# Two-layer attention kernel: the residual, the statistics and the next layer's weight split are moved tile by tile into the last group of the first layer

**Profiler page.** One profiled execution on the slowest core, in us unless ns is written; L12 is line 12 of the kernel. 1 busy time (PEld: TensorE's weight loads), 2 busy tenths in 40 slices (PEclk: granted clock), 3 DMA queues, 4 the chain that ended last, 5 costly groups with the idle time before them and its releaser, 6 DMA issues.

```text
span 3538.3 us, 57311 instructions
## 1 busy us (share of the span) xinstructions
PE 3333.5 (94%) x21024; PEld 2760.0 (78%) x21024; DVE 2297.2 (65%) x4837; ACT 2363.0 (67%) x4354; POOL 1256.0 (35%) x1431
## 2 busy tenths in 40 slices
PE   5899999999999997999879999999999999979998
PEld 3799999999999996744358999999999999966443
DVE  4666656666665676788456666666666656767883
ACT  2577777777777784177626777777777777823774
POOL 2543343434334321333225343433334342132431
PEclk8999999999999998799979999999999999987999
DMA  4211110111111010000022110111111110100001
GB/s 161 72 31 39 28 43 19 46 28 39 35 32 40 22 63 33 13 16 16 23 92 77 26 43 25 46 31 31 38 29 41 30 40 22 57 33 14 16 16 45
DMA packets 75959, 137.01 MB, mean 39 GB/s; under 512 B 14274, under 2 KB 14788, under 8 KB 75172
## 3 DMA queue, kind: packets, MB, share of 16 engines
q1 hardware_dynamic: 73316, 128.11, 13.0%
q10 hardware_dynamic: 2368, 5.24, 0.4%
HBM read 76.29 MB, written 9.83 MB: 24 GB/s over the span
## 4 chain that ended last, share of the span: by engine, by line
PE 83%; DVE 5%; ACT 5%; issue 3%; POOL 2%; DMA 1%; POOLq 0%; DVEq 0%; SPq 0%; ACTq 0%
PE psum L233 20%; PE psum L235 20%; PE psum L234 20%; PE psum L884 11%; PE psum L1036 4%; PE psum L1014 3%; ACT p L1320 3%; PE psum L995 2%; PE psum L1005 1%; PE psum L1049 1%; DVE nm L1661 1%; DVE junk L1658 1%; DVE xn L1491 0%; DMA pr_x<-in_x 0%; POOL k_st L652 0%
## 5 line engine op out<-in xcount | busy, mean ns | idle before, releaser
L1526 DVE TENSOR_TENSOR pT_lo<-psum,pT_hi 128x512 fp32r<-128x512 f32 (+1 forms) x1024 | 591.6, 619 | 484.4 <-ACT pT_hi L1242 477.4
L1234 ACT ACTIVATE probs<-probs,stat 128x896 f32<-128x896 f32 x512 | 535.7, 1046 | 203.6 <-DVE stat L1518 202.5
L1228 ACT ACTIVATE probs<-psum,stat 128x896 f32<-128x896 f32 x512 | 518.5, 1013 | 101.1 <-DVE stat L1512 100.8
L1512 DVE TENSOR_REDUCE stat<-psum 128x1 f32<-128x896 f32 x512 | 558.9, 1092 | 17.6
L1242 ACT ACTIVATE pT_hi<-psum 128x512 fp32r<-128x512 f32 (+1 forms) x1024 | 500.1, 544 | 65.5 <-PE psum L884 60.3
L233 PE MATMUL psum<-pT_hi,v_lo 128*128 128x256 f32 x1792 | 499.4, 279 | 7.6 <-issue 7.6
L235 PE MATMUL psum<-pT_hi,v_hi 128*128 128x256 f32 x1792 | 499.4, 279 | 0.0
L234 PE MATMUL psum<-pT_lo,v_hi 128*128 128x256 f32 x1792 | 498.1, 278 | 0.0
L884 PE MATMUL psum<-ident,probs 128*128 128x128 f32 x3584 | 475.4, 273 | 0.2
L605 POOL TENSOR_TENSOR qT_lo<-q_f,qT_hi 128x512 fp32r<-128x512 f32 x128 | 166.3, 1299 | 855.2 <-ACT qT_hi L1159 855.2
L233 PE MATMUL psum<-kT_hi,qT_lo 128*128 128x512 f32 (+1 forms) x1024 | 416.6, 407 | 13.3 <-ACT probs L1228 4.8
(11 more groups left out here) (228 smaller groups left out, 6909.2 us busy)
## 6 DMA issues: line engine op xcount, KB each, us to landing
swp<-raw SPq DMA_DIRECT2D x320, 128.0 KB, 2.4
w_st<-in_wq SPq DMA_DIRECT2D x64, 256.0 KB, 2.7
w_st<-in_wo SPq DMA_DIRECT2D x64, 256.0 KB, 2.7
pr_x<-in_x SPq DMA_DIRECT2D x1, 4096.0 KB, 14.0
xn<-in_x ACTq DMA_DIRECT2D x2, 2048.0 KB, 9.3
w_st<-in_wk SPq DMA_DIRECT2D x16, 256.0 KB, 2.6
w_st<-in_wv SPq DMA_DIRECT2D x16, 256.0 KB, 2.6
g_scratch<-xn SPq DMA_DIRECT2D x2, 2048.0 KB, 7.4
```

The costliest lines, as they stand in the source:

```text
L1228: act.activation(probs[:, t % 3, :], psum[:, 2 * (t % 2):2 * (t % 2) + 2, :] .rearrange("p a n -> p (a n)")[:, 0:KEYS], ACT.Exp, bias=stat ...
L1234: act.activation(probs[:, t % 3, :], probs[:, t % 3, :], ACT.Copy, scale=stat[:, 2, t % 4:t % 4 + 1])\
L1512: dve.tensor_reduce(stat[:, 0, t % 4:t % 4 + 1], psum[:, 2 * (t % 2):2 * (t % 2) + 2, :] .rearrange("p a n -> p (a n)")[:, 0:KEYS], AX.X, ...
L1526: dve.tensor_tensor(pT_lo[dst], psum[:, TA + k, 0:n * P].rearrange("p (k n) -> p k n", k=n), pT_hi[dst].bitcast(F), ALU.subtract).then_inc ...
```

**Starting point.**

| what | value |
|---|---|
| time, median of 3 (lowest to highest) | 3542.34 us (3541.32 to 3545.69) |
| the profiled execution | 3540.04 us, span 3538.3 us |
| TensorE busy | 3333.5 us, 94% of the span |
| VectorE / ScalarE / GpSimd busy | 65% / 67% / 35% |
| chain that ended last | TensorE 83%, VectorE 5%, ScalarE 5%, issue 3%, GpSimd 2% |
| line 1577 (first step of the residual) | 4 times, at 1377.7 us first and at 3131.8 us last |
| line 1584, statistics of four tiles | 2.47 us |
| line 1250 / 1532, `oT_hi` / `oT_lo` at the end of the last group | 0.38 us / 0.42 us |

**Task.**

```python
# B, S, E = 2, 1024, 512
x = L0_attn_hidden_states
xn = _layernorm(x)
s = _L0_attn_ref(xn, ...)        # 32 heads, 8 kv heads, D 128, keys with |i - j| < 128 masked
g = _silu(_L0_ffn_ref(xn, ...))
x = x + s * g                    # residual of the first layer
xn = _layernorm(x)               # mean, variance, (x - m) / sqrt(v + eps)
s = _L1_attn_ref(xn, ...)        # 32 heads, 8 kv heads, D 16, causal
g = _silu(_L1_ffn_ref(xn, ...))
x = x + s * g
return x
```

**Modification.** GpSimd computes the residual of tiles 0 to 6 (`residual`) and both parts of the second layer's weights in eight pieces (`w1_split`) while the last group runs. VectorE computes each tile's statistics (`stats1`) and normalizes tiles 0 to 5 in steps of the last group and of the steps after it; tiles 6 and 7 follow after the loop. `x_s` and `g_s` lie where `xT_hi` and `xT_lo` lay, the weights where the first layer's tables and staging buffers lay, and `w1_lo` where `w1_f` lies. The factor 0.5 is put into the evacuation of V. `gx_loaded` and `xx_loaded` count two transfers each. The semaphore `bias_loaded` is new.

```diff
--- before.py
+++ after.py
@@ -70,9 +70,16 @@
         with xts:
             xT_hi = sbuf(xts, "xT_hi", [P, EC, S], R)
             xT_lo = sbuf(xts, "xT_lo", [P, EC, S], R)
+        xgs = ExitStack()
+        with xgs:
+            x_s = sbuf(xgs, "x_s", [P, NT - 1, E])
+            g_s = sbuf(xgs, "g_s", [P, NT - 1, E])
         p1 = sbuf(ctx, "p1", [P, 3, GQ, 512])
         sumT = sbuf(ctx, "sumT", [P, 2, S])
         acc = sbuf(ctx, "acc", [P, NT, E])
+        st1 = sbuf(ctx, "st1", [P, NT, 6])
+        mv1 = sbuf(ctx, "mv1", [P, NT, 2])
+        rs1 = sbuf(ctx, "rs1", [P, NT])
         psum = ctx.enter_context(nc.psum_tensor("psum", [P, 8, 512], F))
         g0_dram = nc.dram_tensor("g0_scratch", [B * S, E], F, kind="Internal").ap()
         sums_dram = nc.dram_tensor("sums_scratch", [B, KV1 // 2, 2 * GQ, S], F, kind="Internal").ap()
@@ -159,26 +166,15 @@
         with phd:
 
 
-            q1 = sbuf(phd, "q1", [P, NT, E])
-            gx = sbuf(phd, "gx", [P, NT, E])
-            k1 = sbuf(phd, "k1", [P, NT, KV1 * D1])
-            bias_b = sbuf(phd, "bias_b", [P, E])
-            q_st = sbuf(phd, "q_st", [P, 2, NT, GQ, HS], R)
-            k_st = sbuf(phd, "k_st", [P, 2, NT, 2, HS], R)
-            v_st = sbuf(phd, "v_st", [P, NT, KV1, VS])
-            ctxT = sbuf(phd, "ctxT", [P, EC, S])
             phc = ExitStack()
             with phc:
-                w1_f = sbuf(phc, "w1_f", [P, EC, W1N + E])
                 w1_hi = sbuf(phc, "w1_hi", [P, EC, W1N + E], R)
+                phf = ExitStack()
+                with phf:
+                    w1_f = sbuf(phf, "w1_f", [P, EC, W1N + E])
                 w1_lo = sbuf(phc, "w1_lo", [P, EC, W1N + E], R)
-                st1 = sbuf(phc, "st1", [P, NT, 6])
-                mv1 = sbuf(phc, "mv1", [P, NT, 2])
-                rs1 = sbuf(phc, "rs1", [P, NT])
-                ra = sbuf(phc, "ra", [P, QK1])
-                rb = sbuf(phc, "rb", [P, QK1])
-                g_lin = sbuf(phc, "g_lin", [P, 2, E])
-                g_exp = sbuf(phc, "g_exp", [P, 2, E])
+                x_last = sbuf(phc, "x_last", [P, E])
+                g_last = sbuf(phc, "g_last", [P, E])
             kT1 = sbuf(phd, "kT1", [P, 3, S], R)
             wo1 = sbuf(phd, "wo1", [P, EC, E])
             y_sb = sbuf(phd, "y_sb", [P, 2, E])
@@ -189,6 +185,18 @@
             rc1 = sbuf(phd, "rc1", [P, 2 * GQ * S // P])
             junk = sbuf(phd, "junk", [P, 4, 512], BF)
             o_st = sbuf(phd, "o_st", [P, 2, 512])
+            gx = sbuf(phd, "gx", [P, NT, E])
+            q1 = sbuf(phd, "q1", [P, NT, E])
+            k1 = sbuf(phd, "k1", [P, NT, KV1 * D1])
+            bias_b = sbuf(phd, "bias_b", [P, E])
+            q_st = sbuf(phd, "q_st", [P, 2, NT, GQ, HS], R)
+            k_st = sbuf(phd, "k_st", [P, 2, NT, 2, HS], R)
+            v_st = sbuf(phd, "v_st", [P, NT, KV1, VS])
+            ctxT = sbuf(phd, "ctxT", [P, EC, S])
+            ra = sbuf(phd, "ra", [P, QK1])
+            rb = sbuf(phd, "rb", [P, QK1])
+            g_lin = sbuf(phd, "g_lin", [P, 2, E])
+            g_exp = sbuf(phd, "g_exp", [P, 2, E])
 
 
         s = {n: sem(n) for n in (
@@ -332,6 +340,9 @@
             return None
 
         LAST = GQ * (NU - 1) + 10
+        W1_STEP = (W1N + E) // 2
+        STATS_AT = {NS - 12: 0, NS - 11: 1, NS - 10: 2, NS - 7: 3, NS - 4: 4, NS: 5, NS + 4: 6}
+        XN_AT = {NS + 1: (0, 1), NS + 2: (2, 3), NS + 3: (4,), NS + 5: (5,)}
 
 
 
@@ -484,16 +495,20 @@
 
 
                 sp.wait_ge(s["q_ready"], NQ * (b + 1))
-                sp.dma_start(q1[:], xb).then_inc(s["xx_loaded"], 16)
+                sp.wait_ge(s["k_ready"], 2 * KV0 * (b + 1))
+                sp.wait_ge(s["w_ready"], NI * (b + 1))
                 sp.wait_ge(s["g0_stored"], 16 * (b + 1))
-                sp.dma_start(gx[:], g0b).then_inc(s["gx_loaded"], 16)
-                sp.wait_ge(s["oproj_evac"], NU * (b + 1))
+                sp.dma_start(g_s[:], g0b[:, 0:NT - 1, :]).then_inc(s["gx_loaded"], 16)
+                sp.dma_start(x_s[:], xb[:, 0:NT - 1, :]).then_inc(s["xx_loaded"], 16)
                 for h in range(2):
                     cs = slice(2 * h, 2 * h + 2)
                     sp.dma_start(w1_f[:, cs, 0:W1N], a["w_qkv1"][:, cs, :]).then_inc(s[f"w1_loaded{h}"], 16)
                     sp.dma_start(w1_f[:, cs, W1N:], weff_dram.rearrange("p (c e) -> p c e", c=EC)[:, cs, :])\
                         .then_inc(s[f"w1_loaded{h}"], 16)
-                sp.dma_start(bias_b[:], a["bias1"].partition_broadcast(P)[:, 0, :]).then_inc(s["w1_loaded1"], 16)
+                sp.dma_start(g_last[:], g0b[:, NT - 1, :]).then_inc(s["gx_loaded"], 16)
+                sp.dma_start(x_last[:], xb[:, NT - 1, :]).then_inc(s["xx_loaded"], 16)
+                sp.wait_ge(s["oproj_evac"], NU * (b + 1))
+                sp.dma_start(bias_b[:], a["bias1"].partition_broadcast(P)[:, 0, :]).then_inc(s["bias_loaded"], 16)
 
                 def store(t):
 
@@ -627,16 +642,48 @@
                         rope(LUMP_AT[t - 1])
 
 
-                for h in range(2):
-                    pool.wait_ge(s["x1_stats"], 2 * b + h + 1)
-                    pool.tensor_tensor(rs1[:, 4 * h:4 * h + 4], rs1[:, 4 * h:4 * h + 4], minus_half[:, 0:4], ALU.pow)\
-                        .then_inc(s["x1_rstd"], 1)
-                    if h == 0:
-                        pool.wait_ge(s["w1_hi_done"], 2 * b + 1)
-                        pool.tensor_tensor(w1_lo[:, 0:2, :], w1_f[:, 0:2, :], w1_hi[:, 0:2, :].bitcast(F), ALU.subtract)\
-                            .then_inc(s["w1_lo_done"], 1)
-
-
+                def residual(t):
+
+                    pool.wait_ge(s["oproj_evac"], NU * (b + 1) - NT + t + 1)
+                    pool.tensor_tensor(acc[:, t, :], acc[:, t, :], g_s[:, t, :], ALU.mult).then_inc(s["x1_mul"], 1)
+                    pool.wait_ge(s["x1_mul"], (NT - 1) * b + t + 1)
+                    pool.tensor_tensor(acc[:, t, :], acc[:, t, :], x_s[:, t, :], ALU.add).then_inc(s["x1_sum"], 1)
+
+                def w1_split(n):
+
+                    c, cols = n // 2, slice(W1_STEP * (n % 2), W1_STEP * (n % 2) + W1_STEP)
+                    if n % 4 == 0:
+                        pool.wait_ge(s[f"w1_loaded{n // 4}"], 32 * (b + 1))
+                    pool.tensor_copy(w1_hi[:, c, cols], w1_f[:, c, cols]).then_inc(s["w1_hi_done"], 1)
+                    pool.wait_ge(s["w1_hi_done"], 8 * b + n + 1)
+                    pool.tensor_tensor(w1_lo[:, c, cols], w1_f[:, c, cols], w1_hi[:, c, cols].bitcast(F), ALU.subtract)\
+                        .then_inc(s["w1_lo_done"], 1)
+
+                def rstd1(lo, hi):
+
+                    pool.wait_ge(s["x1_stats"], NT * b + hi)
+                    pool.tensor_tensor(rs1[:, lo:hi], rs1[:, lo:hi], minus_half[:, 0:hi - lo], ALU.pow).then_inc(s["x1_rstd"], 1)
+
+                pool.wait_ge(s["gx_loaded"], 32 * (b + 1))
+                pool.wait_ge(s["xx_loaded"], 32 * (b + 1))
+                residual(0)
+                residual(1)
+                residual(2)
+                for n in range(3):
+                    w1_split(n)
+                residual(3)
+                w1_split(3)
+                w1_split(4)
+                rstd1(0, 4)
+                residual(4)
+                w1_split(5)
+                w1_split(6)
+                residual(5)
+                w1_split(7)
+                rstd1(4, 6)
+                residual(6)
+                rstd1(6, 7)
+                rstd1(7, 8)
 
                 def k_stack(g, ts, done):
 
@@ -954,7 +1001,7 @@
                     if t >= 1:
                         u = t - 1
                         if u == 0:
-                            pe.wait_ge(s["w1_lo_done"], 2 * (b + 1))
+                            pe.wait_ge(s["w1_lo_done"], 8 * (b + 1))
                         pe.wait_ge(s["xT_lo_done"], ONE + 2 * NT * b + NT + u + 1)
                         if u >= 2:
                             pe.wait_ge(s["qkv_evac"], ONE + NT * b + u - 1)
@@ -1253,7 +1300,7 @@
                     for f in range(V_FILLS):
                         act.wait_ge(s["v_psum"], V_FILLS * (KV0 // 2 * b + p) + f + 1)
                         act.activation(v_hi[:, 2 * f:2 * f + 2, :],
-                                       psum[:, M if f % 2 == 0 else O, :].rearrange("p (k n) -> p k n", k=2), ACT.Copy)\
+                                       psum[:, M if f % 2 == 0 else O, :].rearrange("p (k n) -> p k n", k=2), ACT.Copy, scale=0.5)\
                             .then_inc(s["v_hi_done"], 1)
 
                 for t in range(LAST + 1):
@@ -1286,10 +1333,7 @@
                         w_hi(n)
 
 
-                for h in range(2):
-                    act.wait_ge(s[f"w1_loaded{h}"], (32 + 16 * h) * (b + 1))
-                    act.activation(w1_hi[:, 2 * h:2 * h + 2, :], w1_f[:, 2 * h:2 * h + 2, :], ACT.Copy)\
-                        .then_inc(s["w1_hi_done"], 1)
+                act.wait_ge(s["x1_stats"], NT * (b + 1) - 1)
                 for t in range(NT + 1):
```

(79 more changed lines are left out.)

**After the run.** New time over old: 0.9921, so faster.

The changed kernel took 3515.47 us (median of 4, 3512.97 to 3517.51) against 3543.07 us of the kernel before: ratio 0.9921, 95% interval 0.9904 to 0.9938. It is 27.6 us faster; 41 us were forecast, and the time lies 3.5 us above the range.

A forecast was written before the change was run, and what follows sets the result against it. Where the change acts, the prediction took the kernel as bound by a serial chain, with TensorE idle for 22.04 us. Its terms, 2 x (21 + 2 - 2.5) = 41 us off 3542.3, gave 3501 us, range 3493 to 3512.

The forecast's parts named there:

- The gap: From last add into acc to first projection matmul: it should start near 1380.3 us, 21 us less per batch.
- The clock: First tile's q, k, v matmuls after the gap: the clock gives back an estimated 2 us per batch.
- The 0.75: After the gap in the kernel before: average granted clock, at which the first matmul takes 0.76 us.
- The price in the last group: Last group: VectorE lags by a few microseconds, TensorE catches part of it; 2.5 us lost per batch.
- The split on GpSimd: Last group: GpSimd has room; the split of the weights takes some 27 us.
- The feared wait for GpSimd: Last group: each of VectorE's five statistics, about 1.2 us each, may wait up to a GpSimd instruction more.
- what is added falls into the last group: Last group: all added work falls there, where TensorE is busy for all of 79.60 us and VectorE for 62.33 us.

The follow-up runs named there:

- the two kernels whose stretch took 1151 us: Kernel before with an unused 64-byte tile behind acc, ratio 1.0013; changed kernel with an unused 32-byte tile behind rs1, ratio 0.9896.

**Why the prediction was wrong.**

The main cause of the measured gain is the closed gap at the change from the first to the second layer. From the last add into `acc` to the first tile's q, k, v on VectorE the kernel before took 30.4 and 31.0 us (first and second batch), the changed kernel 6.8 and 6.7 us: 47.9 us gained. The time fell by only 27.6 us (23.9 us between the two profiled executions), and the largest part given back, 11.2 us, is lost in the first seven groups of each batch, because the new tiles moved the addresses of the first layer's tiles. The forecast had taken everything ahead of the last group as unchanged.

- **The gap (forecast: 21 us less per batch until the first projection matmul): right.** From the last add to that matmul the kernel before took 23.9 us in both batches, the changed kernel 2.3 us: 21.6 us less.
- **The weights were a second chain as long as the first.** In the kernel before, the last low part of the weights was ready at 1398.3 us and the first normalized tile at 1398.8 us; VectorE computes the one directly ahead of the other. With residual, statistics and normalization where the change puts them, but with the weights loaded and split late again, TensorE waited 23.59 us for `w1_lo`, and the kernel took 3548.6 us against 3543.3 us. This half of the change gives nothing as it was run, with all eight pieces of the split on GpSimd alone, which took 18.2 us (1385.45 to 1403.70 us). Split over three engines as in the kernel before, the late weights would cost less: ScalarE's first rounding ended there at 1386.37 us and GpSimd's subtraction takes 6.95 us, so an estimate from these rows is weights that are ready some 16 us after the last add. That, and the other half alone (weights early, statistics late), was not run.

```profile
1384.03 2.34 ACT L1291 ACTIVATE w_hi<-w_f 128x2560 fp32r<-128x2560 f32 x1 [10.72 <-DMA w_f<-weff_scratch]
```

- **The clock (forecast: 2 us per batch): right.** From the first projection matmul to the first tile's evacuation the kernel before took 6.5 and 7.1 us at a granted clock that averaged 0.61 over the gap and that tile; the changed kernel took 4.5 us at 1.00. It isn't certain in every execution: in the changed kernel with 224 bytes of padding the first batch took 6.1 us, at 0.79 over gap and tile. The 0.75 that the forecast used for the time after the gap is an average from 1392 us on, so 6.9 us of the gap are in it; the size of 2 us came out all the same.
- **The price in the last group (forecast: 2.5 us per batch): right in size.** Step 244 to the last add took 1.6 and 2.9 us longer. Of the second batch's 2.9 us, 1.7 us lie in the emptying of the pipeline, where the kernel before had run at a granted clock of 1.00 and the changed one ran at 0.92 (19.9 against 21.5 us); with the padding it took 19.9 us again. The steps with the moved statistics (244 to 255) took 1.5 and 1.2 us longer. The split on GpSimd, forecast at some 27 us, took eight times 2.3 us, about 18 us. The feared wait for GpSimd did not come where it was feared: the `tensor_scalar` of the statistics took 153 or 154 ns in all 16 executions, also beside a running GpSimd instruction. It came elsewhere: one normalization in each batch took 1516 ns where the median is 539 ns, and it ended 0.3 us after a GpSimd addition of 1.39 us beside it.

```profile
L1600 DVE TENSOR_SCALAR rs<-mv x16: 153/154/154, 1323.3 to 3127.2; 128x1 f32<-128x1 f32 x16
```

```profile
L1606 DVE TENSOR_SCALAR gx<-acc,mv,rs x16: 536/539/1516, 1374.3 to 3132.7; 128x512 f32<-128x512 f32 x16
```

- **The step that failed: "what is added falls into the last group".** That sentence took the seven groups ahead of it, about 1149 us per batch, as untouched, and the memory layout as free. Three small tiles placed ahead of the first layer's tiles moved these by 288 bytes, and step 8 to step 244 went from 1149.1 to 1154.7 us in each batch: 11.2 us in two batches, a term that the sum didn't have. An unused 32-byte tile in the kernel before, and nothing else, made the same 1154.7 us, and 3554.2 us against 3541.2 us. With 224 unused bytes in the changed kernel, so that the tiles lay 512 bytes above their old places, the stretch took 1149.2 us again and the kernel 3497.6 us against 3543.3 us: 45.7 us less, where the forecast said 41.
- **Where it sits.** The median of the matmuls of `xT_hi` with the query weights is 389 ns in the kernel before, 396 ns in the changed one, 395 ns with the 32-byte tile alone, and 389 ns with the 224 bytes. From start to start, the 684 recorded matmuls of `xT` with the query weights took 157.0 us of the first batch's stretch in the kernel before and 159.9 us both in the changed one and with the 32-byte tile: 3.0 of the 5.6 us. The products with V make another 1.5 us (285.3 against 286.9 us). In the two kernels whose stretch took 1151 us, the query matmuls lost 2.2 us as well, but the products with V and with the output weights each gained some 0.3 us. So different operands react to different moves, and no single rule for one tile is shown.
- The Trainium skill, page "SBUF — State Buffer", section "Operand start alignment", requires only that an operand starts at a multiple of its element size, and adds that this is about legality and that its runs timed nothing. All starts here are legal by that; the runs above add the speed.
- **What else was given back.** From the last tile's q, k, v of the first batch to step 8 of the second, the kernel before took 453.0 us and the changed one 458.8 us; the five other kernels took 455.6 to 458.6 us. The loss is not spread evenly, so it is not the loss of the first seven groups again. About 1.9 us of it arise within 26 us in which the granted clock was 1.00 in the kernel before and 0.87 in the changed one; it was below 1.00 there in all five others too, the two padded kernels before among them, so the change's instructions don't make it; one profiled execution of each kernel doesn't tell what does. Some 3 us more arise at the start of the second batch, where VectorE normalizes while GpSimd computes `wa_lo`. In the changed kernel the two instructions began within 0.02 us of each other, and VectorE's took 2.61 us instead of 0.54 us. The kernel with the late weights met the same coincidence (2.67 us, and 458.6 us in all); the kernel that has its layout but early weights did not (455.6 us). So it hangs on the timing between the two engines, and not on the layout alone. The rows are the clock of the 26 us in the kernel before and the changed one, then the two instructions in the changed kernel and VectorE's in the kernel before:

```profile
1703.20:1729.20 26.00, 23.12 (x154) 9.96 (x150) 10.93 (x38) 17.72 (x41) 6.86 (x11) 1.00 0.16 38
```

```profile
1687.50:1713.50 26.00, 23.77 (x143) 10.28 (x139) 10.48 (x38) 17.08 (x38) 6.27 (x10) 0.87 0.16 38
```

```profile
1787.90 2.61 DVE L1467 TENSOR_SCALAR xn<-xn,sma 128x512 f32<-128x512 f32 x1
...
1787.88 2.35 POOL L625 TENSOR_TENSOR wa_lo<-wa_f,wa_hi 128x1024 fp32r<-128x1024 f32 x1 [0.81 <-ACT wa_hi L1226]
```

```profile
1801.47 0.54 DVE L1423 TENSOR_SCALAR xn<-xn,sma 128x512 f32<-128x512 f32 x1
```

- **Left open.** It wasn't tried which pair of tiles must keep which distance: the residue of the first tile modulo 256 sorts all the kernels run (64: 1149 us, 128: 1151 us, 96: 1155 us), but `xT` stayed in all of them, so its distance to the others sorts them as well. Three residues in seven kernels are also too few to show that the period is 256 bytes.

**What to carry to other kernels.**

Look for every chain that ends with a gap, not the longest alone, and move its work to where the engines have slack. Treat a new tile, however small, as a change of every tile behind it: put it last, or pad until an untouched stretch takes its old time again, and compare that stretch in both traces first. A loss that grows evenly over code that the change doesn't touch is a sign of layout; one that arises at a single place is not.

**What the runs showed of the hardware.**

- The start address of tiles changes the pace of TensorE by 0.1 to 0.5% at granted clock 1.00: 1149.1, 1151 and 1154.7 us for the same stretch, the same to within 0.7 us in both batches of each kernel.
- It isn't a matter of 64-byte alignment alone: the kernel before, moved by 64 bytes, took 1150.5 and 1151.2 us there and 1.0013 (1.0004 to 1.0022) of its time.
- A `tensor_scalar` of 128x4 took 2.39 us while GpSimd ran its 6.95 us subtraction, and 0.17 us in the same kernel when GpSimd ran nothing. One of 128x1 took 0.15 us while GpSimd ran a 1.56 us subtraction, and one of 128x512 took 2.61 us instead of 0.54 us beside a GpSimd subtraction of 2.35 us. The Trainium skill, page "SBUF — State Buffer", section "SBUF: two separate sides", describes an exclusive lock of one port pair between the two engines, held for the whole instruction, which a VectorE instruction needs only in a 2-port mode or with two inputs in SBUF. The 2.39 and 2.61 us agree with it; no run here shows which mode an instruction ran in, so the 0.15 us neither confirms nor contradicts it.
